# Attention behind a graph network and an LSTM: where the last head is masked, how states are turned, and who normalises x1

## The edit

The masks of heads 0 to 2 now wait for the exponentials of heads 0 to 2 of the group before; the masks of head 3 are written at the head of `scores`, and the scores of head 3 run one step behind those of the others. A group's scores are reported in two parts, and the maximum of a head waits for its part. All states are transposed straight out of `state`; the gather is gone. GpSimd normalises two of the four batches of x1 from group 3 on, VectorE the other two. On TensorE, `turn_states` moves ahead of the third head's probabilities and `turn_outputs` to the end of the body before; on VectorE, `scale` moves ahead of the second maximum.

```diff
 # GpSimd
-            def gather_state(g, q):
-                if not exists(g) or g < IN_PLACE:
-                    return
-                reach(pool, hgT_mm, g - 1)
-                pool.tensor_copy(hg[q][:], state[:, :, bass.ds(g * GB, GB)].rearrange("k t b -> k b t")).then_inc(hg_done, 1)
...
+                reach(pool, x1_half, g - FIRST + 1)
                 pool.tensor_tensor(z[q][:], z[q][:], x1_of(g), ALU.add).then_inc(z_done, 1)
+            def half_norm1(g, q):
+                if not exists(g):
+                    return
+                pool.wait_ge(rstd1_done, g + 1)
+                for b in range(GB // 2, GB):
+                    last = pool.tensor_scalar(x1_of(g)[:, b, :], y[q][:, b, :], mv1[q][:, b, 0:1], rstd1[q][:, b:b + 1],
+                                              ALU.subtract, ALU.mult)
+                last.then_inc(x1_half, 1)
...
-            pool.wait_ge(hid_done, ALL_JOBS)
             def body(g, q):
                 r = (q + 1) % 2
                 add_x1(g - 2, q)
                 norm2(g - 3, r)
                 rstd_1(g + 3, r)
+                half_norm1(g + 3, r)
                 rstd_2(g - 2, q)
-                gather_state(g + 5, r)
 # TensorE
             def turn_states(g, q):
...
-                if g < IN_PLACE:
-                    pe.wait_ge(hid_done, HALF_JOBS)
-                else:
-                    pe.wait_ge(hg_done, g - IN_PLACE + 1)
+                pe.wait_ge(hid_done, HALF_JOBS if g < GROUPS // 2 else ALL_JOBS)
...
-                    h = state[:, :, g * GB + b] if g < IN_PLACE else hg[q][:, b, :]
-                    mm = pe.transpose(bank[:, HGT_BANK.get(g, TOKEN_BANK), batch(b)], h, ident[:])
+                    mm = pe.transpose(bank[:, HGT_BANK.get(g, TOKEN_BANK), batch(b)], state[:, :, g * GB + b], ident[:])
...
             def masks(g):
...
-                    pe.wait_ge(exp_done, g * HEADS)
+                    pe.wait_ge(exp_done, g * HEADS - 1)
                 for c in range(HEADS):
-                    for h in range(HEADS):
+                    for h in range(HEADS - 1):
...
+            def last_mask(g):
+                h = HEADS - 1
+                rows = head(h)
+                reach(pe, exp_done, g * HEADS)
+                for c in range(HEADS):
+                    pe.matmul(bank[head(c), S_BANK[h], :].rearrange("i (b j) -> i b j", b=GB), ident_bf[rows, rows],
+                              mask[rows, h - c:h - c + 1, :].to_broadcast([HEAD_DIM, GB, P]), start=True, stop=False)
             def scores(g, q):
...
-                for b in range(GB):
+                last_mask(g)
+                for step in range(GB + 1):
                     for h in range(HEADS):
+                        b = step if h < HEADS - 1 else step - 1
+                        if not 0 <= b < GB:
+                            continue
                         mm = pe.matmul(bank[:, S_BANK[h], batch(b)], queries[q][head(h), batch(b)], keys[q][head(h), batch(b)],
                                        start=False, stop=b == GB - 1)
-                mm.then_inc(s_mm, 1)
+                        if b == GB - 1 and h >= HEADS - 2:
+                            mm.then_inc(s_mm, 1)
...
             def body(g, q):
                 r = (q + 1) % 2
-                if g != LAST + 1:
+                if g > LAST + 1:
                     turn_outputs(g - 2, q)
...
                 scores(g + 1, r)
+                turn_states(g + 4, q)
                 turn_probs(g, 2)
-                turn_states(g + 4, q)
-                if g == LAST:
+                if g <= LAST:
                     turn_outputs(g - 1, r)
                 turn_probs(g, 3)
 # VectorE
-                dve.wait_ge(s_mm, g + 1)
+                dve.wait_ge(s_mm, g * 2 + (1 if h < HEADS - 1 else 2))
...
-                for b in range(GB):
+                for b in range(GB if g < FIRST else GB // 2):
                     last = dve.tensor_scalar(x1_of(g)[:, b, :], y[q][:, b, :], mv1[q][:, b, 0:1], rstd1[q][:, b:b + 1],
                                              ALU.subtract, ALU.mult)
                 last.then_inc(x1_done, 1)
...
+                scale(g - 2, q)
                 maximum(g, 1)
-                scale(g - 2, q)
```

More of the change, by code:

```diff
@@ L40 @@
 FIRST = 3
-IN_PLACE = 5
 MASKED = -1e30
@@ L166, in build @@
         early_mem.close()
-        hg = [sb(ctx, f"hg{q}", [P, GB, STEPS]) for q in range(2)]
         y = [sb(ctx, f"y{q}", [P, GB, DIM]) for q in range(2)]
@@ L281, in build @@
             sem(s) for s in ("cell_done", "tanh_done", "hid_done", "hid_hi_done", "hid_split", "last_hi_done", "last_split"))
-        hg_done, hgT_mm, y_done, bn1_done, mv1_done, rstd1_done, x1_done = (
-            sem(s) for s in ("hg_done", "hgT_mm", "y_done", "bn1_done", "mv1_done", "rstd1_done", "x1_done"))
+        hgT_mm, y_done, bn1_done, mv1_done, rstd1_done, x1_done, x1_half = (
+            sem(s) for s in ("hgT_mm", "y_done", "bn1_done", "mv1_done", "rstd1_done", "x1_done", "x1_half"))
         x1T_mm, x1T_done, q_mm, q_done, k_mm, k_done, v_mm, v_done = (
@@ L740, in turn_x1 @@
                 pe.wait_ge(x1_done, g + 1)
+                reach(pe, x1_half, g - FIRST + 1)
                 if g not in X1T_BANK:
@@ L1257, in residual1 @@
                 reach(dve, x1_done, g - 1)
+                reach(dve, x1_half, g - 1 - FIRST)
                 dve.tensor_tensor(y[q][:], bank[:, HGT_BANK.get(g, TOKEN_BANK), :].rearrange("t (b d) -> t b d", b=GB),
@@ L1283, in copy_k @@
                 dve.wait_ge(k_mm, g + 1)
-                reach(dve, s_mm, g - 1)
+                reach(dve, s_mm, (g - 1) * 2)
                 dve.tensor_copy(keys[q][:], bank[:, K_BANK.get(g, TOKEN_BANK), :]).then_inc(k_done, 1)
@@ L1366, in last_half @@
                     dve.wait_ge(rden_done, g + 1)
+                    dve.wait_ge(x1_half, g - FIRST + 1)
                 heads = slice(half.start * HEADS, half.stop * HEADS)
```

## The computation

```python
h = relu(einsum('ts,bsh->bth', adj, x @ Wg0 + bg0))      # x: 64 x 128 x 128, adj: 128 x 128
h = relu(einsum('ts,bsh->bth', adj, h @ Wg1 + bg1))
for p in range(1, 5):                                    # windows of p steps, an LSTM over each
    last = lstm_last(Wih[p-1], Whh[p-1], bih[p-1], bhh[p-1], windows(h, p))
    h[:, last_step_of_each_window, :] = last
x = layernorm(x + h)                                     # called x1 in the kernel
q, k, v = heads(x @ W)                                   # 4 heads of 32
scores = einsum('bhid,bhjd->bhij', q, k) / sqrt(32) + where(adj == 0, -inf, 0)
out = layernorm(x + einsum('bhij,bhjd->bhid', softmax(scores), v))
```

## The kernel as it stood

| what | value |
|---|---|
| time, median of 3 runs | 483.06 us (482.63 to 483.33) |
| time of the profiled execution, and its span | 483.48 us, 481.6 us |
| TensorE busy, share of the span | 454.6 us, 94% |
| ScalarE | 369.3 us, 77% |
| VectorE | 364.0 us, 76% |
| GpSimd | 222.3 us, 46% |
| mean granted TensorE clock, share of full | 0.992 |
| ScalarE busy in the stretch from 403 to 441 us | 36.20 of 38.00 us |
| VectorE busy there | 35.03 of 38.00 us |
| GpSimd busy there | 30.88 of 38.00 us |

### One profiled run, no edit

How to read it: one execution, slowest core, us unless ns; L and a number is a source line. 1 busy time by engine, 2 the same in 40 slices (tenths; PEclk the granted TensorE clock), 3 DMA queues, 4 the chain that set the end, 5 groups by cost and what they waited for, 6 DMA issues and landing times.

```text
span 481.6 us, 9894 instructions
## 1 busy us (share of the span) xinstructions
PE 454.6 (94%) x3477; PEld 367.1 (76%) x3477; DVE 364.0 (76%) x780; ACT 369.3 (77%) x990; POOL 222.3 (46%) x245
## 2 busy tenths in 40 slices
PE   8999999999999999999999999988999999999862
PEld 7899998868777899999888787856766676666651
DVE  1787788888776877777665568575899999999756
ACT  3788888887667666676755745688999999999993
POOL 1033334445454433343422223311488888887654
PEclk9999999999999999999999999998999999999998
DMA  6331120100000000000000001000011131120002
GB/s 176 110 88 61 49 61 22 44 1 0 1 2 0 1 1 1 0 0 2 0 1 0 0 24 44 1 22 23 25 46 45 53 83 47 46 67 25 24 24 86
DMA packets 30509, 15.73 MB, mean 33 GB/s; under 512 B 1121, under 2 KB 30465, under 8 KB 30465
## 3 DMA queue, kind: packets, MB, share of 16 engines
q1 hardware_dynamic: 30112, 15.01, 10.9%
q10 hardware_dynamic: 352, 0.15, 0.1%
HBM read 10.96 MB, written 4.19 MB: 31 GB/s over the span
## 4 chain that ended last, share of the span: by engine, by line
PE 73%; ACT 16%; DVE 6%; issue 4%; POOL 1%; POOLq 0%; DVEq 0%; ACTq 0%
PE bank L588 17%; PE bank L589 16%; PE bank L590 16%; ACT probs L1034 11%; PE bank L804 4%; DVE neg_max L1232 3%; PE bank L622 3%; PE bank L818 3%; PE bank L599 3%; PE bank L756 3%; PE bank L609 3%; PE bank L734 2%; PE bank L793 1%; ACT gate L989 1%; PE bank L848 1%
## 5 line engine op out<-in xcount | busy, mean ns | idle before, releaser
L989 ACT ACTIVATE gate<-bank,gate_bias 128x512 f32<-128x512 f32 (+1 forms) x182 | 112.7, 666 | 22.2 <-PE bank L590 21.2
L1034 ACT ACTIVATE probs<-bank,neg_max 128x128 f32<-128x128 f32 x256 | 91.8, 415 | 8.2 <-DVE neg_max L1232 8.2
L495 POOL TENSOR_TENSOR cell<-gate,cell 128x512 f32<-128x512 f32 (+1 forms) x32 | 43.1, 1347 | 80.3 <-ACT gate L989 80.1
L588 PE MATMUL bank<-state_hi,wih_lo 128*128 128x512 f32 (+1 forms) x182 | 71.6, 393 | 1.5 <-ACT gate L944 0.9
L590 PE MATMUL bank<-state_hi,wih_hi 128*128 128x512 f32 (+1 forms) x182 | 70.9, 390 | 0.0
L589 PE MATMUL bank<-state_lo,wih_hi 128*128 128x512 f32 (+1 forms) x182 | 70.9, 390 | 0.0
L995 ACT ACTIVATE cell_tanh<-cell 128x512 f32<-128x512 f32 (+1 forms) x50 | 30.7, 614 | 50.5 <-DVE cell L1213 45.8
L1034 ACT ACTIVATION_READ_ACCUMULATOR probs<-bank,neg_max 128x1 f32 x256 | 64.9, 254 | 0.0
L588 PE MATMUL bank<-hid_hi,whh_lo 128*128 128x512 f32 (+1 forms) x128 | 49.8, 389 | 0.0
L589 PE MATMUL bank<-hid_lo,whh_hi 128*128 128x512 f32 (+1 forms) x128 | 49.1, 383 | 0.0
L590 PE MATMUL bank<-hid_hi,whh_hi 128*128 128x512 f32 (+1 forms) x128 | 48.9, 382 | 0.0
(11 more groups left out here) (133 smaller groups left out, 1052.9 us busy)
## 6 DMA issues: line engine op xcount, KB each, us to landing
xr<-in_x SPq DMA_DIRECT2D x32, 256.0 KB, 2.8
out_dram<-res SPq DMA_DIRECT2D x15, 256.0 KB, 2.4
w_raw<-in_L_gnn_Wih SPq DMA_DIRECT2D x4, 256.0 KB, 3.7
w_raw<-in_L_gnn_Whh SPq DMA_DIRECT2D x3, 256.0 KB, 3.3
out_dram<-res_last SPq DMA_DIRECT2D x2, 128.0 KB, 2.1
wqkv<-in_L_gnn_W SPq DMA_DIRECT2D x1, 192.0 KB, 3.0
wg<-in_L_gnn_Wg ACTq DMA_DIRECT2D x2, 64.0 KB, 2.4
bg_rows<-in_L_gnn_bg SPq DMA_DIRECT2D x2, 64.0 KB, 4.9
```

What stands on the lines that cost most here:

```text
L495: pool.tensor_tensor(c, columns(gate[j.turn][GATE_F], j.p), c, ALU.mult).then_inc(kept_done, 1)
L588: pe.matmul(out_bank, lo, x_hi, start=first, stop=False)
L989: act.activation(columns(gate[j.turn][k], p), columns(bank[:, j.banks + k, :], p), GATE_FUNCTION[k], bias=gate_bias[:, 4 * (p - 1) + k:4 * ...
L1034: e = act.activation(probs[h][:, b, :], bank[:, S_BANK[h], batch(b)], ACT.Exp, bias=neg_max[:, h, b:b + 1], accum_out=den[q][:, b * HEADS ...
```

## Expected

The prediction took the loop from last exponentials through masks, scores and first maximum to bound each group; 14 times 0.34 us is 4.8 us, so 483.06 less 4.8 gives 478.3 us, range 476.2 to 481.3.

## Measured

The kernel needs nearly the same time, 0.42% more.

The changed kernel takes 485.22 us (485.03 to 485.29, six runs) against 483.13 us for the kernel before in the same session: a ratio of 1.0042, 95% interval 1.0032 to 1.0052. It is slower by 2 us, where 4.8 us less was forecast.

The account below looks back on a forecast made before the run.

Parts of the forecast that it names:

- That the loop binds: Attention stage: last exponentials, masks (0.44 us), scores (1.10 us), first maximum and next exponentials hold back each group, every 9.49 us.
- That a quarter of the masks costs a quarter of the time: Attention loop on TensorE: four of sixteen masks stay, 0.11 us of 0.44 us, so the loop loses about 0.33 us.
- The costs on TensorE: Attention stage: added 0.28 and 0.11 us on TensorE, mostly paid for by TensorE's other waits.
- one more step of scores: TensorE, attention stage: the last head's scores run one step late, costing about a quarter of 1.10 us.
- the states in place: TensorE, attention stage: four states turned in place take 0.55 us instead of 0.44 us.
- two operations of 0.83 us: GpSimd, per group: takes these and gives up a gather of 1.08 us, 0.59 us more, within its idle time.
- half of the normalisation taken from VectorE: Attention stage: half of the x1 normalisation leaves VectorE, helping TensorE's other waits pay for most of its added costs.
- The way to a slower kernel: TensorE, not the loop, sets the pace: 0.1 us more in 14 groups, 484.5 us; slower was given 0.10.
- the idle 0.45 us: ScalarE's wait per group for the first maximum, about all that shortening the loop can bring; without any idle moment 476.5 us.

## Afterwards

### Why the prediction was wrong

**That the loop binds.** The prediction held that a group is as long as the loop of last exponential, masks, scores, first maximum and exponentials. This was right, though the rows that it cites do not show it: the chain before leaves the scores for TensorE's next work and VectorE's later maxima. What shows it is that ScalarE's only regular idle time before was the one for the first maximum (4.9 us in 11 groups), and that in every kernel the masks in the loop start 0.05 to 0.15 us behind the last exponential, so the loop closes without slack. One turn of each kernel by stretches, in us, from the times of ScalarE and TensorE:

| kernel | last exponential's end to first mask in the loop | first mask to next exponential | that exponential to the end of the last | sum |
|---|---|---|---|---|
| before | 0.05 | 2.34 | 7.10 | 9.49 |
| changed | 0.15 | 2.27 | 7.23 | 9.65 |
| changed, all sixteen masks behind the last exponential | 0.06 | 2.32 | 7.21 | 9.59 |
| changed, turned outputs back in their old place | 0.15 | 2.27 | 7.10 | 9.52 |
| changed, waits for keys and queries ahead of the earlier masks | 0.05 | 2.27 | 7.23 | 9.55 |
| changed, both of the last two | 0.05 | 2.28 | 7.09 | 9.42 |

**That a quarter of the masks costs a quarter of the time.** This step failed: "A quarter of 0.44 us is 0.11 us, so the loop loses about 0.33 us." Sixteen masks had taken 0.44 us because they run side by side, not one after another. The trace of before already showed it: all sixteen start within 0.1 us and last 0.385 us each.

```profile
L793 PE MATMUL bank<-mask,ident_bf x16: 384/384/385, 403.4 to 403.5; 32*32 32x512 bf16 x16
```

Four of them took 0.39 us. With the sixteen put back into the loop a group took 9.60 us, against 9.55 with four and the same waits: the split is worth 0.05 us, not 0.33. Nor did the other heads' scores run beside the last head's masks, though they do not need them: masks are products of 32 by 32 and scores of 32 by 128. With the masks given the shape of the scores, the scores started 0.01 us behind the first mask instead of 0.33, and the stretch to the next exponentials shrank by 0.30 us, in a kernel that also put the last head's scores behind all others.

**What made it slower.** With so little gained, two small new waits in the same loop decided, and they are the main cause of the slower kernel; the prediction had put both at nothing without a word. First, the mask that now ends the loop's wait also waited for keys and queries; it started 0.14 us behind the last exponential instead of 0.04. With those two waits moved ahead of the earlier masks the kernel took 483.45 us, 1.0012 times the kernel before. Second, the fourth head's probabilities were turned 0.81 us behind the start of the next exponentials instead of 0.07, and ScalarE, which copies them between two heads, waited 0.15 us. With the turned outputs back in their old place the kernel took 483.48 us, ratio 1.0012; with GpSimd's gather back instead (and x1 on VectorE alone), 483.65 us, ratio 1.0019. With the waits and the turned outputs both mended it took 481.89 us, ratio 0.9977: together they account for more than the whole loss of 0.42%.

**The costs on TensorE.** The prediction counted one more step of scores, 0.28 us, and 0.11 us for the states in place, and judged them by whether TensorE has idle time for them. The sizes were off in opposite directions: from the first score to the next product TensorE took 1.20 us instead of 1.10, and the states took 0.19 us more than from the gathered tile in the same place (the 0.55 us had been read ahead of the attention stage; in it they took 0.69). But the question was wrong as well: TensorE did have idle time ahead of the masks (0.35 us a group after). What hurt was where in its order the work stands, ahead of something that ScalarE needs at a fixed moment. The move of the turned outputs, 0.44 us more in that place, was not priced at all.

**VectorE and GpSimd.** That GpSimd had time for two operations of 0.83 us was right: 0.80 us each, and no wait on GpSimd shows. That half of the normalisation taken from VectorE would pay for anything was not: VectorE's wait for the scores grew to 11.4 us in 11 groups, and the kernel with all of x1 on VectorE and the gather back took 9.505 us a group, 0.15 less than the changed one.

**The way to a slower kernel.** It was named at 484.5 us, near the measured 485.2, but for another cause, TensorE setting the pace, so the nearness is luck. None of the kernels in the table shows TensorE setting the pace. Closest is the one with both losses mended, at 9.41 us a group: there TensorE's earlier masks ended at about the same moment as the last exponential, but its next weights still waited 0.34 us a group for ScalarE.

Two of the prediction's sums are loose, without weight for the outcome: 4.8 us needs 0.34 us a group where the step gives 0.33 (4.6 us), and 14 times the idle 0.45 us leads to 476.8 us, not 476.5.

What stays open: why two waits that are long met cost 0.10 us. The half of x1 on GpSimd was not changed alone, and a kernel with the masks in the scores' shape and both losses mended was not tried. By stretches, the changed kernel has 0.10 us a group more ahead of the masks, 0.07 less from the masks to the exponentials, and 0.13 more on ScalarE, where the copy's 0.15 us arrive: 0.16 of the 0.163 measured.

### What to carry to other kernels

Products that run side by side in parts of the array are priced by how long one of them lasts and not by their number; before taking some of them off a path, look at their start times. When the wait that ends a loop is moved to another instruction, see that this instruction waits for nothing else, and put waits that are met early on earlier work. An engine with idle time can still delay another one by its order: for each instruction that moves, ask who needs the instructions behind it, and when.

### What the runs showed of the hardware

- Four masks of 32 by 32 in one row group and four column groups, 512 columns each, started together and were over about as fast as one: 0.39 us for the four, 0.385 for one, 0.44 for sixteen over four row groups. Masks of 32 by 128 in one row group started 0.21 us apart (388.23, 388.45 us).
- With a switch from 32 by 32 to 32 by 128 the next products started 0.33 us behind the first mask, nearly as long as one mask lasts (0.385); without the switch it was 0.01 us.
- With masks and scores in one shape, the record shows scores starting at 388.24 us ahead of a mask at 388.45 us that stands before them in the program.
- Two further waits, long met, ahead of an instruction of TensorE made it follow the third one 0.10 us later (0.14 us instead of 0.04).
- Four states turned in place, read in steps of 64 elements, took 0.69 us to the next instruction, from a contiguous tile 0.50 us.
